# First attention of a 16-sequence block: cell tail moved into it, maxima halved on GpSimd, lags longer by two, layer norm one sequence ahead

## Chip, cores and metric

One NeuronCore of a Trainium2 chip runs the whole program. The metric is the device time of one execution in microseconds. Engines are named as in the profile: PE (TensorE matmul), PEld (its weight loads), DVE (VectorE), ACT (ScalarE), POOL (GpSimd), SP (SyncE, which issues most DMAs).

## The reference

Input x is (16, 512, 128). Two layers, each a layer norm followed by an attention and a second branch, both added to x:

```python
xn = layernorm(x)
x = x + attn0(xn) + cell0(xn)   # 16 heads of 8, causal softmax over 512 keys
#  cell0: c = ft*c + it*gt over the 16 sequences, then
#         h = tanh(xn @ wo.T + c_final @ uo.T + bo)
xn = layernorm(x)
x = x + attn1(xn) + moe(xn)     # attention across the 16 sequences with relative
                                # positions; 8 experts, one per token
```

The change touches only what leads to the first sum, and the second layer norm with its projections.

## The kernel before, in words

The program is a sequence of blocks, each with one instruction list per engine and a barrier behind it. Semaphores tie the engines together; the order in each list is that of the Python loops. Three blocks matter here.

*Projection block* (lines 223 to 434, 0 to 198 us). One round per sequence b: VectorE takes moments (`moments`, three ahead) and normalises (`normal`, two ahead), TensorE transposes and multiplies by the query, key, value, h and gate weights, ScalarE copies queries and keys out and splits them into bf16 parts with GpSimd, SyncE stores the parts to two stacks in HBM (L247). `PARTS` has two buffers, so ScalarE at L287 waits until the parts of sequence b - 2 are stored. The cell state C2 is carried from round to round (L356 to L360). `load_stacks` (L208 to L220) reads the stacks back into `QS` and `KS`, 12 DMAs for half the heads of one sequence. Before, behind the stores of b = 4 it is called four times in a row (sequences 0 and 1, both halves): 48 DMAs on SyncE's queue.

*First attention* (L439 to L659, 198 to 720 us). The work is cut into 384 steps u, 24 per sequence, in groups of 6 (one group of 4 heads). Two steps after each other have the same chunk c of the causal triangle: c = 0 (512 query columns), c = 2 (256), c = 1 (384 and 128). In step u TensorE computes `scores(u)` into one of two pairs of PSUM banks (so it waits for the reduction of step u - 2, L551), then `transposed_scores(u - LAG_S)`, and in every second step `values(u - LAG_V)`. VectorE reduces scores to row maxima (`NM`, L641). The maxima of a group are turned by TensorE (L606, `psN`), split by VectorE into a bf16 part and its bf16 remainder (L650, L652, `NP`), and written by SyncE as two extra rows into the stack of queries (L495); `transposed_scores` of the group waits for these DMAs (`max_in`). ScalarE takes the exponential (L622), GpSimd masks the diagonal blocks (L533). VectorE transposes the output of a group (L634, at LAG_O) and takes the reciprocal of the sums (L636), GpSimd scales (L511), and once per sequence VectorE transposes the scaled output (L658, at LAG_NORM).

*Layer norm block* (L684 to L797, 720 to 848 us). First the cell's part of h, `C2 @ uo`, is multiplied (L709) and copied (L781). Per sequence: GpSimd adds the output bias to X (L697), VectorE adds the cell's part to HX (L784), ScalarE takes the tanh (L755), TensorE multiplies the attention's output (L716, `psB`, two buffers), VectorE adds this and HX to X (L791, L793), takes moments (L92 to L97), waits for GpSimd's power (L206) and normalises (L100); TensorE transposes (L741) and projects (L725, L731), ScalarE copies out (L759 to L771).

## Time and profile before

| | us |
|---|---|
| median of 3 runs (lowest, highest) | 1573.54 (1571.67, 1577.91) |
| the profiled execution, and its span | 1578.02, 1576.3 |

| stretch (us) | PE busy | DVE busy | ACT busy | POOL busy | granted clock | DMA share |
|---|---|---|---|---|---|---|
| 0 to 198 | 153.32 | 116.62 | 98.76 | 102.80 | 0.93 | 0.40 |
| 198 to 720 | 459.37 | 471.95 | 361.79 | 238.34 | 0.96 | 0.19 |
| 720 to 848 | 90.46 | 86.38 | 53.94 | 36.24 | 0.88 | 0.01 |

The rest of the span, to 1576.3 us, is the second attention and the experts. The granted clock is a mean of TensorE's two levels, 1.0 (2.4 GHz) and 0.5 (1.2 GHz). A busy time says how full an engine is over a whole stretch, not what sets the stretch's length; for that the timelines have to be read, in which each row is one instruction or a merged run of them, with the idle time before it and what ended it.

### The profile page before, as it was taken

Reading aid. Unit: us, or ns where it says so; the run is one execution under the profiler, and the core shown is the slowest. Engines: PE = TensorE matmul, PEld = TensorE weight load, DVE = VectorE, ACT = ScalarE, POOL = GpSimd, SP = SyncE. Lnnn points to the kernel's source line nnn. Section 1 sums busy time; section 2 is a strip of 40 time slices with the busy share of each in tenths; the row PEclk is TensorE's granted clock in tenths of the full one; section 3 lists DMA queues with packets and bytes.
Section 4 is the critical chain, followed back from the end, with each engine's and each line's share of the span. In section 5 each row is a group of like instructions: output and inputs, shape, how many; then the busy total and the mean of one; then the engine's idle time right before and its main releaser. Section 6 shows DMA issues by size and latency. Waiting matters only on the chain. (4 is left out here: it accounts for less than half of the span.)

```text
span 1576.3 us, 27078 instructions
## 1 busy us (share of the span) xinstructions
PE 1240.5 (79%) x9698; PEld 574.0 (36%) x9698; DVE 1188.8 (75%) x1905; ACT 644.6 (41%) x1378; POOL 882.9 (56%) x1020
## 2 busy tenths in 40 slices
PE   5959868999989998985775575544896998699996
PEld 3525433333333333333542110001232333277664
DVE  5737579999999999975774999994798776255443
ACT  3526527777777777772443010200010000044442
POOL 4626534444444444443230678888685755467776
PEclk9979969999999999996997765655898999899998
DMA  3344331111212121200000110000000200222221
GB/s 90 105 128 115 97 128 49 57 50 56 58 48 61 46 63 44 62 3 7 1 0 8 38 48 23 0 1 1 0 0 27 102 27 27 54 67 74 74 72 36
DMA packets 72722, 76.73 MB, mean 49 GB/s; under 512 B 18241, under 2 KB 62991, under 8 KB 72463
## 3 DMA queue, kind: packets, MB, share of 16 engines
q1 hardware_dynamic: 63887, 62.36, 13.9%
q0 software_dynamic: 8704, 12.64, 2.7%
q8 instruction: 80, 1.31, 0.4%
q14 instruction: 51, 0.42, 0.1%
HBM read 44.99 MB, written 30.48 MB: 48 GB/s over the span
## 5 line engine op out<-in xcount | busy, mean ns | idle before, releaser
L622 ACT ACTIVATE BIG<-psST 128x512 f32<-128x512 f32 (+1 forms) x768 | 361.8, 523 | 161.5 <-PE psST L583 149.2
L641 DVE TENSOR_REDUCE NM<-psS 128x2 f32<-128x1024 f32 (+3 forms) x512 | 385.9, 804 | 27.4 <-PE psS L569 27.3
L533 POOL TENSOR_SCALAR_AFFINE_SELECT BIG<-BIG 128x256 f32<-128x256 f32 x512 | 201.9, 406 | 280.4 <-ACT BIG L622 280.1
L910 POOL TENSOR_TENSOR BIG<-BIG 128x2048 f32<-128x2048 f32 x32 | 170.3, 5324 | 86.5 <-DVE BIG L1070 86.5
L1070 DVE SCALAR_TENSOR_TENSOR BIG<-BIG,relv,psA 128x1024 f32<-128x1024 f32 (+1 forms) x144 | 160.2, 1158 | 67.4 <-PE psA L1131 66.2
L596 PE MATMUL psO<-BIG 128*32 128x512 f32 (+3 forms) x2048 | 180.0, 446 | 0.3 <-POOL BIG L533 0.2
L560 PE MATMUL psS<-BIG 48*128 48x512 bf16 (+3 forms) x1024 | 152.0, 312 | 33.6 <-DVE NM L641 20.1
L583 PE MATMUL psST<-BIG 50*128 50x512 bf16 (+3 forms) x1024 | 136.9, 305 | 33.7 <-ACT BIG L622 10.1
L1141 PE MATMUL psY<-BIG,WC 128*128 128x512 f32 x256 | 133.0, 646 | 22.7 <-POOL BIG L910 19.4
L905 POOL DMA_INDIRECT sorted_id<-uo_h,pos x64 | 111.3, 1739 | 19.5 <-issue 19.5
L560 PEld LDWEIGHTS psS<-BIG 48*128 48x128 bf16 x1024 | 50.1, 94 | 162.9 <-DVE NM L641 140.5
L565 PE MATMUL psS<-BIG 64*128 64x128 bf16 x1024 | 106.5, 223 | 0.0
L1115 PE MATMUL psA<-BIG,uo_h 128*32 128x512 f32 x256 | 55.6, 956 | 58.5 <-DVE BIG L1005 58.5
L902 POOL DMA_INDIRECT sorted_x<-HX,pos x64 | 77.1, 1204 | 43.5 <-DVE eb L989 24.3
L1265 PE MATMUL psGU<-OT_all,BIG 128*128 x288 | 99.4, 468 | 0.0
L1300 POOL DMA_INDIRECT BIG<-x_rows,BIG x72 | 73.5, 1020 | 38.9 <-issue 20.2
L569 PE MATMUL psS<-BIG 64*128 64x64 bf16 x1024 | 94.3, 191 | 0.0
L1310 POOL DMA_INDIRECT out<-BIG x72 | 73.4, 1019 | 29.8 <-issue 19.5
L1115 PE MATMUL psA<-PQ,uo_h 128*32 128x256 f32 x512 | 58.3, 540 | 35.8 <-DVE PQ L1005 32.9
L1141 PEld LDWEIGHTS psY<-BIG,WC 128*128 128x128 f32 x256 | 45.9, 199 | 107.5 <-issue 81.8
L945 ACT ACTIVATE BIG<-psY,bout 128x2048 f32<-128x2048 f32 x4 | 7.9, 1967 | 188.1 <-PE psY L1141 188.1
L1005 DVE SCALAR_TENSOR_TENSOR PQ<-BIG,relk 128x1024 f32<-128x1024 f32 (+3 forms) x88 | 81.4, 993 | 0.4
(167 smaller groups left out, 2160.9 us busy)
## 6 DMA issues: line engine op xcount, KB each, us to landing
q_stack<-BIG SPq DMA_DIRECT2D x32, 192.0 KB, 2.7
k_stack<-BIG SPq DMA_DIRECT2D x32, 192.0 KB, 2.9
BIG<-q_stack SPq DMA_DIRECT2D x64, 96.0 KB
BIG<-k_stack SPq DMA_DIRECT2D x64, 96.0 KB
sorted_x<-BIG SPq DMA_DIRECT2D x8, 576.0 KB, 5.5
BIG<-sorted_x SPq DMA_DIRECT2D x72, 64.0 KB
X<-in_x SPq DMA_DIRECT2D x16, 256.0 KB, 3.5
BIG<-q_stack SPq DMA_DIRECT2D x64, 64.0 KB
```

Source lines behind the costliest of these rows:

```text
L533: ins = nc.gpsimd.affine_select(block_of, block_of, [[0, 2], [1, P]], ALU.is_ge, 0.0, base=0, channel_multiplier=-1)
L560: nc.tensor.matmul(psS[:, 2 * (u % 2) + ab, c0:c1], QS[r, s, 2 * g + hp, qb * P:(qb + 1) * P], KS[r, s, 2 * g + hp, 0:(qb + 1) * P], start ...
L565: nc.tensor.matmul(psS[:, 2 * (u % 2) + ab, c1 - P:c1], EM[r, 0, :], EM[r, 2, :], start=False, stop=False)
L583: ins = nc.tensor.matmul(psST[:, (2 * v + ab) % 3, c0:c1], KS[r, s, 2 * g + hp, kb * P:(kb + 1) * P], QS[r, s, 2 * g + hp, q0:S], start=Tr ...
L596: ins = nc.tensor.matmul(psO[GW * h:GW * (h + 1), q0:S], VG[:, n % 2, kb, HG * g + h, :], PR[:, (v - 1 + h // 2) % PRING, h % 2, c0:c1], s ...
L622: nc.scalar.activation(PR[:, v % PRING, ab, 0:w], psST[:, (2 * v + ab) % 3, 0:w], ACT.Exp)\
L641: ins = nc.vector.tensor_reduce(NM[:, u // GU % 2, :, hp, qb], psS[:, 2 * (u % 2):2 * (u % 2) + 2, c0:c0 + (qb + 1) * P], AX.X, ALU.max, n ...
L905: pool.indirect_dma_start(sorted_id, bass.IndirectOffsetOnAxis(pos[:, j:j + 1], 0), idf[:, j:j + 1], None).then_inc(id_scattered, 16)
L910: nc.gpsimd.tensor_tensor(PV[:, k % 3, 0], PV[:, k % 3, 0], PV[:, k % 3, 1], ALU.add).then_inc(pv_added, 1)
L1070: ins = nc.vector.scalar_tensor_tensor(PV[:, k % 3, g, a0:a1, :], keys(VT1, k0 + 2 * (a0 - i0), a1 - a0), relv1[:, delta + MAXREL:delta + ...
L1115: ins = nc.tensor.matmul(psA1[32 * i:32 * i + 32, t % 4, s], heads1[:, r, :], (PQ0, PQ1)[half][:, r, i, :], start=(r == 0), stop=(r == 1))
L1141: ins = nc.tensor.matmul(psY1[:, i, :], wout[:, :], PV[:, k % 3, 0, i, :], start=(cc == 0), stop=(cc == HB - 1))
```

## The change

What it does, in the order of the program:

- Projection block: the four calls of `load_stacks` stand one each behind the stores of b = 6, 7, 8 and 9. At the end TensorE multiplies the final cell state by `uo_h` and VectorE copies it to `CU` (in C2).
- First attention: GpSimd adds `CU` to HX (behind mask 7 of a sequence), the output bias to X (behind 12) and HX to X (behind 18); ScalarE takes the tanh of HX (behind exponential 10).
- Maxima: GpSimd makes the bf16 part and the remainder of a group's maxima, three operations of 128x16 (`halve_maxima`, two groups ahead of its masks). One product of TensorE turns both parts (32 rows), one copy of VectorE takes them to `NP`. The product stands a step later (step 3 in place of 2) and in another bank, the copy a step later too.
- All lags (`LAG_S`, `LAG_V`, `LAG_O`, `LAG_NORM`) are larger by 2. A constant added to the negated maxima is gone.
- Layer norm block: the adds, tanh and product above are gone from it; moments are taken one sequence ahead of the normalisation, and `psB` has three buffers in place of two.

```diff
-LAG_S = 14
-LAG_V = 18
-LAG_O = 19
-LAG_NORM = 22
+LAG_S = 16
+LAG_V = 20
+LAG_O = 21
+LAG_NORM = 24
...
-                    if b == 4:
+                    if 6 <= b < 10:
+                        s, half = (b - 6) // 2, (b - 6) % 2
                         sp.wait_ge(stack_clear, 1)
-                        for s in range(2):
-                            sp.wait_ge(parts_stored[s], 64)
-                            for half in range(2):
-                                load_stacks(sp, s, s, half)
+                        sp.wait_ge(parts_stored[s], 64)
+                        load_stacks(sp, s, s, half)
...
+                dve.wait_ge(cu_ps, 1)
+                nc.vector.tensor_copy(CU, psVH[:, :, 0:D])
...
+                pe.wait_ge(c_ready, B + 1)
+                pe.wait_ge(vh_out, B)
+                for t in range(NST):
+                    ins = nc.tensor.matmul(psVH[:, t, 0:D], C2[:, t * P:(t + 1) * P], uo_h[:, :], start=True, stop=True)
+                ins.then_inc(cu_ps, 1)
...
+                sp.dma_start(ab_row[:, :], a["attn_bo"].to_broadcast([P, D])).then_inc(ab_in, 16)
...
+                def halve_maxima(j):
+                    m = NM[:, j % 2].rearrange("p a h q -> p (a h q)")
+                    pool.wait_ge(max_done, GU * (j + 1))
+                    if j:
+                        pool.wait_ge(nt_done, j)
+                    nc.gpsimd.tensor_copy(NH_[:, :], m).then_inc(n_halves, 1)
+                    pool.wait_ge(n_halves, 3 * j + 1)
+                    nc.gpsimd.tensor_copy(NB[:, 0], NH_[:, :]).then_inc(n_halves, 1)
+                    nc.gpsimd.tensor_tensor(NB[:, 1], m, NH_[:, :], ALU.subtract).then_inc(n_halves, 1)
+                halve_maxima(0)
+                halve_maxima(1)
                 for v in range(NALL):
...
+                    if v % GU == 1 and v // GU + 2 < NGB:
+                        halve_maxima(v // GU + 2)
+                    if v % BU == 7:
+                        nc.gpsimd.tensor_tensor(HX[:, v // BU], HX[:, v // BU], CU, ALU.add).then_inc(h_pre, 1)
+                    if v % BU == 12:
+                        nc.gpsimd.tensor_tensor(X[:, v // BU], X[:, v // BU],
+                                                ab_row[:, :].unsqueeze(1).to_broadcast([P, NST, D]), ALU.add).then_inc(x_bias, 1)
+                    if v % BU == 18:
+                        pool.wait_ge(h_tanh, v // BU + 1)
+                        pool.wait_ge(x_bias, v // BU + 1)
+                        nc.gpsimd.tensor_tensor(X[:, v // BU], X[:, v // BU], HX[:, v // BU], ALU.add).then_inc(x_h, 1)
...
-                    if u % GU == 4 and u >= GU:
-                        pe.wait_ge(n_split, u // GU * 2)
...
-                    if u >= GU and u % GU == 2:
+                    if u >= GU and u % GU == 3 and u // GU <= NGB:
                         pe.wait_ge(max_done, min(u - 1, NALL))
-                        nc.tensor.transpose(psN, NM[:, (u // GU - 1) % 2].rearrange("p a h q -> p (a h q)"), ident[:, :])\
-                          .then_inc(nt_done, 1)
+                        pe.wait_ge(n_halves, 3 * (u // GU))
+                        nc.tensor.transpose(psN, NB[:, :, :].rearrange("p t n -> p (t n)"), ident[:, :]).then_inc(nt_done, 1)
...
+                    if v % BU == 10:
+                        act.wait_ge(h_pre, n + 1)
+                        nc.scalar.activation(HX[:, n], HX[:, n], ACT.Tanh).then_inc(h_tanh, 1)
...
-                        nc.vector.tensor_scalar(NP[:, 0, :], psN, GAIN, None, ALU.add).then_inc(n_split, 1)
-                        dve.wait_ge(n_split, 2 * j + 1)
-                        nc.vector.scalar_tensor_tensor(NP[:, 1, :], psN, GAIN, NP[:, 0, :],
-                                                       ALU.add, ALU.subtract).then_inc(n_split, 1)
+                        nc.vector.tensor_copy(NP[:, :], psN).then_inc(n_split, 1)
...
-                    if n >= 2:
-                        pe.wait_ge(x1_ready, n - 1)
+                    if n >= 3:
+                        pe.wait_ge(x1_ready, n - 2)
...
+                moments(0)
                 for b in range(B):
                     if b + 1 < B:
-                        tanh_argument(b + 1)
...
+                        moments(b + 1)
+                    normal(b)
```

VectorE's list in one group of the first attention, before: L641 is a reduction, L650 and L652 the split, L634 and L636 the output's transposition and reciprocal.

```order
L641 TENSOR_REDUCE NM<-psS 128x2 [waits s_done] x2
L650 TENSOR_SCALAR NP<-psS 16x128 [waits max_in2,nt_done]
L652 SCALAR_TENSOR_TENSOR NP<-psS,NP 16x128 [waits n_split]
L641 TENSOR_REDUCE NM<-psS 128x2 [waits s_done] x3
L641 TENSOR_REDUCE NM<-psS 128x2
L641 TENSOR_REDUCE NM<-psS 128x2 [waits s_done]
L641 TENSOR_REDUCE NM<-psS 128x2
L634 STREAM_TRANSPOSE BIG<-psO 128x512 [waits scaled,pv_done]
L636 RECIPROCAL BIG<-BIG 128x16 [waits o_evac]
```

The same stretch now (L655 reduction, L646 and L648 transposition and reciprocal, L664 the copy, L669 the transposition of the scaled output, once per sequence):

```order
L655 TENSOR_REDUCE NM<-psS 128x2 [waits n_halves,s_done]
L655 TENSOR_REDUCE NM<-psS 128x2 [waits s_done]
L646 STREAM_TRANSPOSE BIG<-psO 128x512 [waits scaled,pv_done]
L648 RECIPROCAL BIG<-BIG 128x16 [waits o_evac]
L655 TENSOR_REDUCE NM<-psS 128x2 [waits s_done]
L664 CAST NP<-psS 32x128 [waits max_in1,nt_done]
L655 TENSOR_REDUCE NM<-psS 128x2 [waits s_done] x2
L655 TENSOR_REDUCE NM<-psS 128x2
L655 TENSOR_REDUCE NM<-psS 128x2 [waits s_done]
L655 TENSOR_REDUCE NM<-psS 128x2
L669 STREAM_TRANSPOSE OT_all<-BIG 128x512 [waits scaled]
```

The transposition and reciprocal moved from ahead of the two reductions over 1024 columns to behind them, and the split became one copy, a reduction later.

TensorE's list before, from the scores of step 3 of a group to those of step 4 (L560 to L569 scores, L583 transposed scores, L596 values, 256 columns):

```order
L560 MATMUL psS<-BIG 128x256 [waits max_done]
L560 MATMUL psS<-BIG 128x256
L565 MATMUL psS<-BIG 128x128 x2
L569 MATMUL psS<-BIG 128x64 x2
L583 MATMUL psST<-BIG 128x512 [waits exp_done]
L583 MATMUL psST<-BIG 128x512
L596 MATMUL psO<-BIG 32x256 [waits masked]
L596 MATMUL psO<-BIG 32x256 x3
L560 MATMUL psS<-BIG 128x384 [waits n_split,max_done]
```

The same place now (L569 to L578 scores, L616 the maxima's product, L592 transposed scores, L605 values, 512 columns):

```order
L569 MATMUL psS<-BIG 128x256 [waits max_done]
L569 MATMUL psS<-BIG 128x256
L574 MATMUL psS<-BIG 128x128 x2
L578 MATMUL psS<-BIG 128x64 x2
L616 MATMUL psS<-ident,NB 32x128 [waits n_halves,max_done]
L592 MATMUL psST<-BIG 128x384 [waits exp_done]
L592 MATMUL psST<-BIG 128x384
L592 MATMUL psST<-BIG 128x128 x2
L605 MATMUL psO<-BIG 32x512 [waits masked,o_evac]
L605 MATMUL psO<-BIG 32x512 x3
L569 MATMUL psS<-BIG 128x384 [waits max_done]
```

Between these two scores now stand the maxima's product and the values product over 512 columns, where before there was the one over 256.

## Rows read from the trace of the kernel before

**Rows 1.** Timeline of SyncE's queue, projection stage (start, duration, engine, line, operation, count, idle):
```profile
62.39 1.23 SPq L247 DMA_DIRECT2D q_stack<-BIG  x2
...
71.42 1.23 SPq L247 DMA_DIRECT2D q_stack<-BIG  x2
...
74.27 3.99 SPq L220 DMA_DIRECT2D BIG<-q_stack  x6
...
99.21 2.85 SPq L247 DMA_DIRECT2D q_stack<-BIG  x2
...
194.59 1.24 SPq L247 DMA_DIRECT2D k_stack<-BIG  x2
```
**Rows 2.** Timeline of ScalarE, projection stage:
```profile
111.46 0.69 ACT L287 ACTIVATE BIG<-psQ,BIG 128x512 f32<-128x512 f32 x1 [22.17 <-DMA k_stack<-BIG]
```
**Rows 3.** Timeline, VectorE's last operation of the projection stage:
```profile
192.16 1.46 DVE L360 SCALAR_TENSOR_TENSOR C<-BIG 128x512 f32<-128x512 f32 x1
```
**Rows 4.** Timeline of VectorE, one group of the first attention:
```profile
423.20 0.27 DVE L650 TENSOR_SCALAR NP<-psS 16x128 bf16<-16x128 f32 x1
...
423.71 1.27 DVE L641 TENSOR_REDUCE NM<-psS 128x2 f32<-128x512 f32 x2
425.32 2.48 DVE L641 TENSOR_REDUCE NM<-psS 128x2 f32<-128x768 f32 x4 [0.34 <-PE psS L569]
427.72 0.70 DVE L634 STREAM_TRANSPOSE BIG<-psO 128x512 f32<-128x512 f32 x1
...
428.63 2.29 DVE L641 TENSOR_REDUCE NM<-psS 128x2 f32<-128x1024 f32 x2
430.83 0.27 DVE L650 TENSOR_SCALAR NP<-psS 16x128 bf16<-16x128 f32 x1
```
**Rows 5.** Timeline of TensorE and its weight loads, the same group:
```profile
423.81 0.10 PEld L583 LDWEIGHTS psST<-BIG 50*128 50x128 bf16 x2 [0.24 <-ACT BIG L622]
...
424.13 0.64 PE L596 MATMUL psO<-BIG 128*32 128x256 f32 x8
...
428.80 1.06 PE L596 MATMUL psO<-BIG 128*32 128x512 f32 x8
...
430.15 0.28 PE L606 MATMUL psS<-ident,NM 128*16 128x128 f32 x1
```
**Rows 6.** Groups of GpSimd, 0 to 850 us (count, busy us, mean ns, idle before):
```profile
L533 POOL TENSOR_SCALAR_AFFINE_SELECT BIG<-BIG 128x256 f32<-128x256 f32 x512 | 201.9, 406 | 280.4 <-ACT BIG L622 280.1
...
L511 POOL TENSOR_TENSOR BIG<-BIG 128x128 f32<-128x128 f32 x64 | 25.9, 405 | 1.9 <-DVE BIG L636 1.9
...
L697 POOL TENSOR_TENSOR X<-X,ab_row 128x512 f32<-128x512 f32 x16 | 20.2, 1264 | 5.8 <-DMA bias<-in_in_bias_v 5.8
L206 POOL TENSOR_TENSOR rstd<-rstd 128x4 f32<-128x4 f32 x16 | 16.3, 1017 | 76.7 <-DVE rstd L97 76.7
```
**Rows 7.** Timeline of the layer norm stage, one round, and an earlier projection:
```profile
744.73 5.47 PE L731 MATMUL psP<-XT,WP 128*128 128x512 f32 x6
...
764.59 0.69 DVE L784 TENSOR_TENSOR HX<-HX,C 128x512 f32<-128x512 f32 x1
764.61 0.66 PE L741 MATMUL psA<-ident,HX 128*128 128x128 f32 x4 [1.86 <-DVE HX L100]
...
765.91 2.82 PE L731 MATMUL psP<-XT,WP 128*128 128x512 f32 x6
...
768.57 1.05 PE L716 MATMUL psB<-WC,OT_all 128*128 128x128 f32 x8
...
769.37 2.06 DVE L100 TENSOR_SCALAR HX<-X,mv,rstd 128x128 f32<-128x128 f32 x4 [1.13 <-POOL rstd L206]
771.46 0.69 DVE L784 TENSOR_TENSOR HX<-HX,C 128x512 f32<-128x512 f32 x1
```
**Rows 8.** Timeline, first product and last copy of the layer norm stage:
```profile
724.97 2.08 PE L709 MATMUL psCU<-uo_h,C 128*128 128x128 f32 x8 [7.29 <-DMA bias<-in_in_bias_v]
...
846.66 0.69 ACT L763 ACTIVATE BIG<-psP,bias 128x512 f32<-128x512 f32 x1 [0.17 <-PE psP L731]
```

More of the change, by code:

```diff
@@ L85, in linker @@
     return link, at, lambda: state["n"]
-def layer_norm(nc, link, stats, mv, rstd, var_ready, wait_rstd, src, dst):
-    for t in range(4):
-        ins = nc.vector.bn_stats(stats[:, t, :], src(t))
-    link(ins, apart=True)
-    for t in range(4):
-        ins = nc.vector.bn_aggr(mv[:, t, :], stats[:, t, :])
-    link(ins)
-    nc.vector.tensor_scalar(rstd[:, 0, :], mv[:, :, 1], EPS, None, ALU.add).then_inc(var_ready, 1)
-    wait_rstd()
-    for t in range(4):
-        ins = nc.vector.tensor_scalar(dst(t), src(t), mv[:, t, 0:1], rstd[:, 1, t:t + 1], ALU.subtract, ALU.mult)
-    return ins
 def program(nc, a, out):
@@ L639, in _ @@
                         dve.wait_ge(s_done, u + 1)
+                        if u % GU == 0 and u >= 2 * GU:
+                            dve.wait_ge(n_halves, 3 * (u // GU - 1))
                         for qb, c0 in CHUNKS[c]:
@@ L644, in _ @@
                         ins.then_inc(max_done, 1)
-                    if u >= GU and u % GU == 1 and u // GU <= NGB:
+                    if u >= GU and u % GU == 2 and u // GU <= NGB:
                         j = u // GU - 1
@@ L733, in _ @@
                 output(0)
+                output(1)
                 for b in range(B):
-                    if b + 1 < B:
-                        output(b + 1)
+                    if b + 2 < B:
+                        output(b + 2)
                     pe.wait_ge(xs_ready, b + 1)
@@ L778, in _, with moments @@
                 link, at, count = linker(dve, c_dve)
-                dve.wait_ge(c_in, 16 * 5)
-                dve.wait_ge(cu_ps, 1)
-                link(nc.vector.tensor_copy(CU[:, :, :], psCU[:, :, :]))
-                def tanh_argument(n):
-                    nc.vector.tensor_tensor(HX[:, n], HX[:, n], CU[:, :, :], ALU.add).then_inc(hs_pre, 1)
-                tanh_argument(0)
+                def moments(b):
+                    k = b % 2
+                    dve.wait_ge(y_ps, b + 1)
+                    nc.vector.tensor_tensor(X[:, b], psB[:, b % 3], X[:, b], ALU.add).then_inc(x1_ready, 1)
+                    dve.wait_ge(x1_ready, b + 1)
+                    if b >= 2:
+                        dve.wait_ge(xs_ready, b - 1)
+                    for t in range(4):
+                        ins = nc.vector.bn_stats(stats1[:, k, t, :], X[:, b, t, :])
+                    link(ins)
+                    for t in range(4):
+                        ins = nc.vector.bn_aggr(mv1[:, k, t, :], stats1[:, k, t, :])
+                    link(ins)
+                    nc.vector.tensor_scalar(var1[:, k, :], mv1[:, k, :, 1], EPS, None, ALU.add).then_inc(var_ready, 1)
@@ L786, in _, with normal @@
+                def normal(b):
+                    k = b % 2
+                    dve.wait_ge(rstd_ready, B + b + 1)
+                    for t in range(4):
+                        ins = nc.vector.tensor_scalar(HX[:, b, t, :], X[:, b, t, :], mv1[:, k, t, 0:1], rstd1[:, k, t:t + 1],
+                                                      ALU.subtract, ALU.mult)
+                    ins.then_inc(xs_ready, 1)
+                moments(0)
                 for b in range(B):
                     if b + 1 < B:
-                        tanh_argument(b + 1)
```

72 lines of the change are left out of this document (22 added, 50 removed).

## The prediction

> **What bounds the kernel now.** I read the busy time by stage first, then the timelines of the three stages that the change touches; everything behind them (from about 848 us on) is the same code and is left out of the sum.
>
> In the projection stage (0 to 198 us) the timeline of SyncE's queue shows one hole. A round lasts 9.03 us (q stores at 62.39 and 71.42), but behind the stores of sequence 4 stand 48 loads of the stacks, which SyncE issues from 74.27 on, and the q store of the next sequence goes out at 99.21 [rows 1]. ScalarE, which needs that buffer again, sits idle for 22.17 us until 111.46 [rows 2]. So the stage is bound by a chain between engines in its ordinary rounds, and once by SyncE's queue.
>
> In the first attention (198 to 720 us) VectorE is nearly full, but not everywhere. The reader is to follow one group of six steps from 423.20 to 430.83, 7.63 us [rows 4]. Three pieces run without a gap: two steps of reductions over 768 columns from 425.32 to 427.72 (2.40), transposition and reciprocal to 428.63 (0.91), and two reductions over 1024 columns to 430.83 (2.20). The fourth, from 423.20 to 425.32 (2.12), holds the two operations that split the maxima and two small reductions, and ends with 0.34 of idling for TensorE. So this piece is set by TensorE, which behind the end of the last wide reduction does scores, transposed scores and the small values product before the next scores [rows 5]. Taking an operation off VectorE there gives nothing by itself; it has to be asked what TensorE does in that piece.
>
> In the layer norm stage (720 to 848 us) it is VectorE's chain: TensorE has work from 764.61 to about 769.6 in a round, and waits 1.86 for the normalised tile [rows 7]. VectorE itself waits 1.13 in each round for GpSimd's power.
>
> **Projection stage: the loads in four parts.** The four quarters of 12 loads go behind the stores of sequences 6, 7, 8 and 9. A quarter costs (99.21 - 74.27) / 4 = 6.2 us of SyncE, a round's stores 74.27 - 71.42 = 2.85, and a load of X some 0.5 [rows 1]: 9.5 us in a round of 9.03. The lateness adds up to about 0.5 x 4 = 2 us, and then goes away in the rounds behind. Bounds: no stall at all, or, if each store behind a quarter takes as long as the one behind all 48 loads did (99.21 to 111.46, 12.25 us, against the 9.03 of a round), 3.2 x 4 = 13 us [rows 1, 2]. I take 2, since the queue builds up over a quarter only, and there is slack of a round. Stage: -22.2 + 2 = **-20**, between -22 and -9.
>
> The products for the cell's part of h (with their copy) now end this stage. They start when VectorE's last state update ends, 192.16 + 1.46 = 193.6 [rows 3]. Eight half products like those at 768.57 take 1.05 at full clock [rows 7], a copy of 512 columns 0.69 like L784 [rows 7], so about 195.5; the last store is issued at 194.59 + 1.24 [rows 1] and has yet to land. I cost it at 0; without that cover it is 1.8.
>
> **First attention.** Edits, per group of six steps:
> - VectorE loses one of two split operations (together 423.71 - 423.20 = 0.51) and keeps one copy of some 0.3.
> - The lags grow by two. The output transposition and its reciprocal (0.91) thereby move into the piece that TensorE sets, and the large values product (1.06 for eight) takes the place of the small one (0.64) there, while the maxima's product (0.28) moves in as well [rows 5].
>
> The piece set by TensorE then lasts 2.12 + (1.06 - 0.64) = 2.54, and with the maxima's product up to 2.82. Ahead of the transposed scores the weight loads waited 0.24 for ScalarE [rows 5], which covers nearly all of the 0.28; I add 0.05: 2.59. VectorE alone would need there 0.91 + 1.27 + 0.3 = 2.48 [rows 4], so TensorE still decides, by 0.1. The rest of the group is 2.40 + 2.20 = 4.60. Sum 7.19 against 7.63: -0.44. Against that stands the second transposition (of the turned output), once in four groups and of 128x512 like the one at 427.72, so 0.70 [rows 4]: before, it lay beside the 0.34 of idling, now it stands between reductions, some 0.4 more, 0.1 per group; and ScalarE's exponentials, which have less air, 0.05. Net -0.29 for about 62 groups: -18. Two more steps of filling and draining, 7.19 / 6 = 1.2 each, +2.4, and one more DMA issue of 0.4 ahead of the first maxima, +0.4, less about 1 for steps that now fit under the first DMA wait. **-16**; I take **-15**. Bounds: -28 (0.44 in each group and nothing against it); and +3, if the 0.28 counts in full and ScalarE takes another 0.2.
>
> The covers: GpSimd gets three small operations per group. Bounds of one: 0.405 is what a 128x128 multiplication takes, and 1.02 a 128x4 power [rows 6]. These are plain casts and a subtraction of 128x16, so I take at most 0.4 each, 1.2 per group. Per block of four groups come two adds of 1.26 and a third like them [rows 6]. GpSimd then has 8 x 0.406 + 0.405 + 1.2 + 0.95 = 5.8 us in a group of 7.2: hidden, behind it four steps of lag. The tanh, some 0.6 once in four groups on ScalarE, is in the 0.05. If GpSimd's cover is gone, the price is a rival below. The removed wait of TensorE for the split is nothing: the reduction it also waits for stands behind the split on VectorE.
>
> **Layer norm stage.** VectorE's round is 764.59 to 771.46, 6.87. It loses two adds (0.72 each with its gap) and the wait of 1.13, which now lies under the next tile's moments: 4.3. TensorE's round: transposes and router 765.91 - 764.61 = 1.30, projections 2.66 (to 768.57), output product 1.0: 4.96 [rows 7]. So TensorE becomes the bound. Start at 724.97 as before [rows 8]. First output at half clock 1.8; moments 2.2 (4.3 less the 2.1 of the normalisation), the second moments 2.2, normalisation 2.1: the first tile is there at 733.3, and three output products are done. Left are 13 x 1.0 + 16 x 3.96 = 76.4. The row at 744.73 shows projections at half clock, 5.47 where 2.8 stand later [rows 7]; I allow 10 us of half clock, so 5 more, and ScalarE's last copy 0.9: end at 815.6. Before, it is 846.66 + 0.69 = 847.35 [rows 8]. -31.8, and for a spell or two at half clock **-29**. Bounds: -34; and -15, if the wait for the power stays and VectorE needs 5.9 in a round.
>
> **Sum.** -20 - 15 - 29 = -64. The profiled execution took 1578.0 us (its span 1576.3 and some 1.7 around it), so 1514 for it; the median of the runs is 4.5 lower, hence **1509.5 us**, I say 1510.
>
> **The rivals.**
> *A, the attention gives nothing (0.15).* The piece set by TensorE grows by the 0.28 in full and by ScalarE's waits, and the group stays at 7.6. For it: TensorE is 90% busy there already. Against it: 0.24 of waiting ahead of the transposed scores. 1525 us.
> *B, the loads or GpSimd hold two stages back (0.15).* Stores late by 3.2 in four rounds, -9 in place of -20; or the layer norm stage keeps VectorE as its bound, -15 in place of -29. In the rows at 769.37 four normalising operations take 2.06 while GpSimd's add runs beside them [rows 7]. After, the power of the next tile stands beside them in place of the add. The Trainium skill (SBUF — State Buffer, section Who interferes with whom) says that a VectorE instruction in its two-port mode and a GpSimd instruction block each other for the whole instruction, so that the 2.06 would stay although the add is gone. By that rule VectorE's round is still 4.3 to 4.6, below TensorE's 4.96, unless the power also starts late. One of the two: about 1522; both: 1535.
> *C, GpSimd becomes the bound of the attention (0.04), slower than before.* Place: the halving of the maxima ahead of their product. If each of the three small operations costs what the power does (1.02 for 128x4), they take 3.05, GpSimd has 3.65 + 3.05 + 0.95 = 7.65 in a group, and its wait for the group's last maximum, with masks queued behind it, comes on top (up to a step, 1.2): 8.8 a group, +1.2 x 64 = +75, total 1574 - 49 + 75 = 1600. It decides from a group of 8.4 on, that is some 2.7 for the three.
> *D, the change doesn't show (0.03):* TensorE falls to half clock in the layer norm stage for good, 16 x 9.5 = 152, which eats the other two gains: 1570.
>
> **Chances.** Forecast 0.63. Its own range is 1495 to 1522. The range reaches over A and B and leaves out C, D and the outer bounds: 1492 to 1538. What a measurement can tell from no change is about 0.5%, 8 us. Faster by more: 0.63 + 0.15 + 0.15 = 0.93; same 0.03; slower 0.04.
>
> **What would show it.** SyncE's rows with q stores every 9 to 9.5 us and no ScalarE wait above 3 us in the first 180 us; VectorE's group at 7.1 to 7.4 us, with its idling still for scores; the three halving rows on GpSimd below 0.4 each; TensorE without waits for the normalised tile, rounds near 5 us, and the layer norm stage some 92 us long. Wrong would be: ScalarE waits of 3 us and more behind each quarter, VectorE waiting for the maxima's product, or a layer norm round above 5.5 us.

## The result and the profile after

The changed kernel takes **1504.58 us** (median of 4 runs, 1501.46 to 1507.19) against 1575.72 (4 runs, 1571.67 to 1578.57) for the kernel before on the same chip: a ratio of 0.9558, 95% interval 0.9522 to 0.9594. 1510 was forecast. The profiled execution took 1501.46 us, its span is 1499.7.

Three stages and the rest of the span, each from the first DMA issue of its block to that of the next one (us). The attention is counted in both kernels from the load of `WC`; in the changed one a DMA of 0.4 us stands ahead of it and falls to the projection stage.

| | projection | first attention | layer norm | rest |
|---|---|---|---|---|
| before | 198.5 | 521.8 | 127.4 | 728.6 |
| after | 179.8 | 501.2 | 91.2 | 727.5 |
| difference | -18.7 | -20.6 | -36.2 | -1.1 |
| forecast | -20 | -15 | -29 | 0 |

Stretches of the changed kernel (busy us and instructions of PE, PEld, DVE, ACT, POOL, granted clock, DMA share, GB/s), which stand beside the table of before:

```profile
0.00:179.30 179.30, 151.07 (x458) 81.96 (x458) 120.15 (x291) 99.19 (x174) 102.38 (x87) 0.98 0.44 118
179.30:680.90 501.60, 437.49 (x6208) 187.85 (x6208) 455.15 (x720) 368.12 (x784) 324.34 (x836) 0.97 0.19 57
680.90:772.00 91.10, 83.34 (x416) 58.35 (x416) 49.89 (x224) 45.29 (x81) 16.51 (x16) 0.91 0.01 3
```

GpSimd's busy time in the attention rose from 238 to 324 us, VectorE's there fell from 472 to 455 and in the layer norm stage from 86 to 50. In that last stage TensorE is now busy for 83 of 91 us. The rest of the span is the same code in every run; in the profiles of the experiments that leave nothing out it lasts 725 to 733 us, so a single profile's lengths carry some us of their own. These sums say who became fuller; the rows below say why the stages became shorter.

*Projection stage.* SyncE's queue (start, duration) and then ScalarE, changed kernel, to be laid beside [rows 1, 2]:

```profile
91.60 3.97 SPq L198 DMA_DIRECT2D BIG<-q_stack  x6
...
98.22 1.29 SPq L225 DMA_DIRECT2D q_stack<-BIG  x2
...
107.70 0.40 SPq L205 DMA_DIRECT2D X<-in_x  x1
108.91 1.28 SPq L225 DMA_DIRECT2D q_stack<-BIG  x2
...
119.57 1.28 SPq L225 DMA_DIRECT2D q_stack<-BIG  x2
```
```profile
117.30 0.69 ACT L264 ACTIVATE BIG<-psQ,BIG 128x512 f32<-128x512 f32 x1 [1.65 <-DMA k_stack<-BIG]
...
128.23 0.69 ACT L264 ACTIVATE BIG<-psQ,BIG 128x512 f32<-128x512 f32 x1 [3.54 <-DMA k_stack<-BIG]
...
138.70 0.69 ACT L264 ACTIVATE BIG<-psQ,BIG 128x512 f32<-128x512 f32 x1 [3.42 <-DMA k_stack<-BIG]
```

The one wait of 22.17 [rows 2] is gone. In its place stand three, 8.61 together. The q store behind the first quarter comes 9.5 us after its forerunner (88.75 to 98.22), as forecast; the next ones come 10.69, 10.66, 10.93 and 10.65 us after one another, and the two behind these (7.76 and 7.43) make up for some of it.

SyncE is not late with its stores in these longer rounds: it is done with its list at 107.70 + 0.40 = 108.10, issues its q store only at 108.91, and stands idle for 1.5 and 1.8 us ahead of the next two. It waits for the parts that GpSimd makes. VectorE and then GpSimd in that round, changed kernel:

```profile
104.51 0.87 DVE L294 BATCH_NORM_STATS2 BIG<-X 128x6 f32<-128x128 f32 x4 [2.31 <-DMA X<-in_x]
```
```profile
106.08 1.39 POOL L349 TENSOR_TENSOR BIG<-BIG,rstd 128x4 f32<-128x4 f32 x1 [4.74 <-DVE BIG L299]
107.44 2.49 POOL L365 TENSOR_TENSOR BIG<-BIG 128x512 bf16<-128x512 f32 x2
```

The load of X stands behind the quarter in SyncE's list. It comes late, VectorE's moments (L294) wait for it, GpSimd's power (L349) for the moments, and the power stands in GpSimd's list ahead of the operations that make the parts (L365). VectorE has four such waits, 2.31, 2.81, 3.08 and 2.80 us. The kernel before has the same chain once, and the wait is longer than the one in [rows 2]:

```profile
109.51 0.87 DVE L317 BATCH_NORM_STATS2 BIG<-X 128x6 f32<-128x128 f32 x4 [24.64 <-DMA X<-in_x]
```

*Attention.* VectorE, one ordinary group and the place where once in four groups the turned output is transposed (L669):

```profile
409.07 0.70 DVE L646 STREAM_TRANSPOSE BIG<-psO 128x512 f32<-128x512 f32 x1
...
409.98 0.63 DVE L655 TENSOR_REDUCE NM<-psS 128x2 f32<-128x512 f32 x1
410.53 0.26 DVE L664 CAST NP<-psS 32x128 bf16<-32x128 f32 x1
...
411.69 4.75 DVE L655 TENSOR_REDUCE NM<-psS 128x2 f32<-128x768 f32 x6 [0.30 <-PE psS L578]
416.35 0.70 DVE L646 STREAM_TRANSPOSE BIG<-psO 128x512 f32<-128x512 f32 x1
...
421.37 0.70 DVE L669 STREAM_TRANSPOSE OT_all<-BIG 128x512 f32<-128x512 f32 x1
```

A group lasts 416.35 - 409.07 = 7.28, against 7.63 in [rows 4]. Groups run 7.25, 7.28, 7.28, 7.88 through nearly the whole stage; the long one has L669. TensorE in the piece that it sets (here of the group before), and GpSimd's halving of the maxima:

```profile
402.23 0.28 PE L616 MATMUL psS<-ident,NB 128*32 128x128 f32 x1
402.48 0.39 PE L592 MATMUL psST<-BIG 50*128 50x384 bf16 x4
402.80 1.07 PE L605 MATMUL psO<-BIG 128*32 128x512 f32 x8
403.80 0.34 PE L569 MATMUL psS<-BIG 48*128 48x384 bf16 x2
```
```profile
414.50 0.20 POOL L522 CAST NH_<-NM 128x16 bf16<-128x16 f32 x1
...
414.92 0.22 POOL L525 TENSOR_TENSOR NB<-NM,NH_ 128x16 f32<-128x16 f32 x1
```

*Layer norm stage.* One round on TensorE, then on VectorE, to be laid beside [rows 7]:

```profile
711.72 1.05 PE L714 MATMUL psB<-WC,OT_all 128*128 128x128 f32 x8
...
713.86 2.82 PE L729 MATMUL psP<-XT,WP 128*128 128x512 f32 x6
716.52 1.05 PE L714 MATMUL psB<-WC,OT_all 128*128 128x128 f32 x8
```
```profile
708.01 0.69 DVE L774 TENSOR_TENSOR X<-psB,X 128x512 f32<-128x512 f32 x1 [1.57 <-PE psB L714]
...
710.14 1.11 DVE L790 TENSOR_SCALAR HX<-X,mv,rstd 128x128 f32<-128x128 f32 x4
```

TensorE has no wait in its round of 716.52 - 711.72 = 4.80. VectorE waits for it, 1.57 in each round, where before TensorE waited 1.86 for VectorE.

### The profile page after: what moved, and what is told of

Read it like the earlier page. It is cut to its first block and busy times, and to the rows that moved or that the text cites. A ratio compares the mean times of both kernels' runs of the same rounds, so it can differ in the third digit from the quotient of the medians.

```text
span 1499.7 us, 27313 instructions
## 1 busy us (share of the span) xinstructions
PE 1214.4 (81%) x9696; PEld 567.7 (38%) x9696; DVE 1139.2 (76%) x1809; ACT 643.0 (43%) x1378; POOL 945.3 (63%) x1244
## 5 line engine op out<-in xcount | busy, mean ns | idle before, releaser
L655 DVE TENSOR_REDUCE NM<-psS 128x2 f32<-128x1024 f32 (+3 forms) x512 | 387.7, 807 | 25.0 <-PE psS L578 24.9
L569 PE MATMUL psS<-BIG 48*128 48x512 bf16 (+3 forms) x1024 | 152.1, 312 | 37.5 <-DVE NM L655 28.5
L605 PE MATMUL psO<-BIG 128*32 128x512 f32 (+3 forms) x2048 | 178.6, 444 | 0.6 <-POOL BIG L533 0.6
L592 PE MATMUL psST<-BIG 50*128 50x512 bf16 (+3 forms) x1024 | 135.5, 302 | 27.0 <-ACT BIG L631 22.8
L569 PEld LDWEIGHTS psS<-BIG 48*128 48x128 bf16 x1024 | 50.0, 94 | 160.9 <-DVE NM L655 132.8
L902 POOL DMA_INDIRECT sorted_x<-HX,pos x64 | 72.1, 1127 | 43.4 <-DVE eb L989 24.2
L578 PE MATMUL psS<-BIG 64*128 64x64 bf16 x1024 | 94.5, 192 | 0.0
L1310 POOL DMA_INDIRECT out<-BIG x72 | 73.4, 1019 | 29.6 <-issue 20.4
```

What stands on the lines that cost most here:

```text
L569: nc.tensor.matmul(psS[:, 2 * (u % 2) + ab, c0:c1], QS[r, s, 2 * g + hp, qb * P:(qb + 1) * P], KS[r, s, 2 * g + hp, 0:(qb + 1) * P], start ...
L592: ins = nc.tensor.matmul(psST[:, (2 * v + ab) % 3, c0:c1], KS[r, s, 2 * g + hp, kb * P:(kb + 1) * P], QS[r, s, 2 * g + hp, q0:S], start=Tr ...
L605: ins = nc.tensor.matmul(psO[GW * h:GW * (h + 1), q0:S], VG[:, n % 2, kb, HG * g + h, :], PR[:, (v - 1 + h // 2) % PRING, h % 2, c0:c1], s ...
L655: ins = nc.vector.tensor_reduce(NM[:, u // GU % 2, :, hp, qb], psS[:, 2 * (u % 2):2 * (u % 2) + 2, c0:c0 + (qb + 1) * P], AX.X, ALU.max, n ...
L1310: pool.indirect_dma_start(rows, bass.IndirectOffsetOnAxis(ids.bitcast(I32)[:, n:n + 1], 0), YB[:, n % 4, :], None, bounds_check=B * S - 1, ...
```

## Experiments

Each was run beside the kernel before on one chip; the ratio is to that kernel, with its 95% interval.

### The loads of the stacks

*The changed kernel with the 48 loads in one piece again.*

```diff
-                    if 6 <= b < 10:
-                        s, half = (b - 6) // 2, (b - 6) % 2
+                    if b == 4:
...
+                        for s in range(2):
+                            sp.wait_ge(parts_stored[s], 64)
+                            for half in range(2):
+                                load_stacks(sp, s, s, half)
```

> The changed kernel with the 48 loads of the stacks once more all behind the stores of sequence 4. Theory (the queue of SyncE is the whole of the projection stage's gain): ScalarE waits some 22 us once, the three waits of 1.7 to 3.5 us go, the stage lasts 198 us in place of 179, and the time is that of the changed kernel plus 18 to 19 us, 1523. Rival (a part of the 19 us comes from the start of the trace or from the cell's product moved there): plus 14 or less, 1518.

Measured: 1520.94 us, 0.9668 (0.9637 to 0.9699). The projection stage is 200.5 long. VectorE waits 25.4 us for X there and ScalarE 22.87 for the stores, each in one place. The attention takes 506.6 in this profile, though nothing was changed in it: its end ran at the lower clock level (0.50 from 687 to 704 us), as told below at LAG_NORM = 28.

*The kernel before with the loads in four parts*, the same lines the other way round.

> The kernel before with this part of the change alone: the four quarters of loads behind sequences 6 to 9. Theory: minus 18 to 19 us, 1557, with three ScalarE waits of 2 to 4 us. Rival (the parts do not add up): the rest of the kernel takes some of it back, minus 12 or less.

Measured: 1557.99 us, 0.9907 (0.9873 to 0.9942); projection stage 179.5. So the split is worth 16.4 us in both kernels (1520.94 - 1504.58, and 1574.4 - 1557.99), each to within some 5 us by the intervals, and no help or harm between it and the rest of the change shows.

*The changed kernel with the loads in eight parts of 6 DMAs*, behind sequences 5 to 12.

```diff
-                    if 6 <= b < 10:
-                        s, half = (b - 6) // 2, (b - 6) % 2
+                    if 5 <= b < 13:
+                        s, half, which = (b - 5) // 4, (b - 5) // 2 % 2, (b - 5) % 2
...
-                        load_stacks(sp, s, s, half)
+                        load_stacks(sp, s, s, half, (which,))
```

> The changed kernel with the loads of the stacks in eight parts of 6 DMAs behind the stores of sequences 5 to 12, in place of four parts of 12. Theory 1, the stall left over is SyncE's lateness behind each quarter (rounds of 10.7, ScalarE waits of 1.65, 3.54 and 3.42): a part then costs 3.1 us, a round of SyncE 6.5, below the 9.03 of a round, the waits vanish and the whole is 3 to 4.5 us shorter, about 1501. Theory 2, the load's bytes slow the stores, however they are split: the same waits, spread over more rounds, and no change (1505).

Measured: 1500.81 us, 0.9522 (0.9496 to 0.9548). SyncE's queue, with one of the parts:

```profile
98.16 1.25 SPq L225 DMA_DIRECT2D q_stack<-BIG  x2
...
100.99 4.08 SPq L198 DMA_DIRECT2D BIG<-q_stack  x6
...
107.19 1.28 SPq L225 DMA_DIRECT2D q_stack<-BIG  x2
...
116.22 1.25 SPq L225 DMA_DIRECT2D q_stack<-BIG  x2
```

The q stores are 9.03 or 9.04 apart, as if nothing were loaded. None of VectorE's waits for X and none of ScalarE's waits for the stores is left, and the stage lasts 175.8, 4.0 less. The same bytes are loaded, so what counts is how much of the loading stands in one round.

The expectation's first theory has the right number and not the right cause. SyncE was not behind with its stores (it stood idle ahead of three of them); the load of X came late, by two terms. The loads of X issued between 95 and 135 us (the last number is the median from issue to landing), in the changed kernel and in the one with eight parts:

```profile
X<-in_x SPq DMA_DIRECT2D x5, 256.0 KB, 7.4
```
```profile
X<-in_x SPq DMA_DIRECT2D x5, 256.0 KB, 3.5
```

Behind the first quarter X is issued at 97.78, 6.2 later than a round without loads would have it (82.50 + 9.03), and lands 6.7 after that in place of 3.4: together 9.5 late. In the round before, X had landed 7.2 ahead of its use (82.50 + 3.4 against 93.08). What is left, 2.3, is VectorE's wait of 2.31. By this estimate neither term alone would have been too long. Over whole runs the difference of the two kernels (3.8 us) is about as large as the intervals; the stage's own length carries the finding.

### The attention: lags, order and the split

*The kernel before with the longer lags alone.*

```diff
-LAG_S = 14
-LAG_V = 18
-LAG_O = 19
-LAG_NORM = 22
+LAG_S = 16
+LAG_V = 20
+LAG_O = 21
+LAG_NORM = 24
```

> The kernel before with the four lags larger by two, nothing else. Theory A (the lags carry most of the attention's gain, since they move the output transposition into the piece that TensorE sets, and let the disturbed groups of 8.0 to 9.7 us pass): the ordinary group falls from 7.63 to 7.2 to 7.4 us and the time by 15 to 20 us, to 1557. Theory B (the two split operations on VectorE are what counts): the ordinary group stays at 7.6 or more; only the disturbed groups go, minus 2 to 6 us, 1571.

Measured: 1574.71 us, 1.0013 (0.9982 to 1.0045), attention 520.0: no change, though the output's transposition moved as in the changed kernel. Two things cancel. The groups disturbed by the maxima's DMAs go (see below, where the attention's forecast is gone over), but the ordinary group falls only from 7.63 to 7.59, and the one with the turned output's transposition grows from 7.81 to 8.17. The timeline of VectorE shows what the lags alone leave standing:

```profile
411.96 0.28 DVE L650 TENSOR_SCALAR NP<-psS 16x128 bf16<-16x128 f32 x1
412.27 0.28 DVE L652 SCALAR_TENSOR_TENSOR NP<-psS,NP 16x128 bf16<-16x128 f32 x1
412.48 0.70 DVE L634 STREAM_TRANSPOSE BIG<-psO 128x512 f32<-128x512 f32 x1
...
414.89 2.49 DVE L641 TENSOR_REDUCE NM<-psS 128x2 f32<-128x768 f32 x4 [0.28 <-PE psS L569]
```

The two split operations stand ahead of the transposition. This one empties `psO`, for which the values product over 512 columns waits (`o_evac`); behind that product come the scores, and behind these the next reduction. From the end of the wide reductions the piece lasts 414.89 - 411.96 = 2.93, in the changed kernel 411.69 - 409.07 = 2.62. The waits of the values product between 300 and 600 us say the same, first in this kernel, then in the changed one:

```profile
  DVE BIG L634: 11.8, 39
```
```profile
  DVE BIG L646: 1.7, 8
```

11.8 / 39 = 0.30 us each time, and the two pieces differ by 0.31.

*The changed kernel with the old lags*, the same four lines back.

> The changed kernel with the four lags back at 14, 18, 19 and 22. Theory A (lags carry the gain): the group rises to 7.6 us or more, since GpSimd's halving waits for the last maximum with masks queued behind it and less lag to hide in: plus 15 to 30 us, 1520 to 1535. Theory B (VectorE's lost operation is the gain): the group stays at about 7.4, the time within 4 us of 1504.6.

Measured: 1535.5 us, 0.978 (0.9743 to 0.9816); attention 533.6, 32 us longer, 6.5 of them from the 61st group on, where the clock is at its lower level (0.50 from 690 to 710 us). The ordinary group is 7.68. So the new order is no good without the lag. VectorE:

```profile
405.44 2.88 DVE L655 TENSOR_REDUCE NM<-psS 128x2 f32<-128x1024 f32 x3
408.68 0.28 DVE L664 CAST NP<-psS 32x128 bf16<-32x128 f32 x1 [0.36 <-PE psS L616]
...
410.42 2.48 DVE L655 TENSOR_REDUCE NM<-psS 128x2 f32<-128x768 f32 x4 [0.86 <-PE psS L578]
```

With the transposition back ahead of the wide reductions, nothing but two small reductions and the copy lies in TensorE's piece, and VectorE waits there, 0.86 for scores alone. The expectation's reason, GpSimd's halving, does not show: TensorE's wait summary from 210 to 680 us lists no wait for it.

*The changed kernel with the split back on VectorE*, at the copy's new place, and with nothing of it on GpSimd.

```diff
-                halve_maxima(0)
-                halve_maxima(1)
...
-                        nc.tensor.transpose(psN, NB[:, :, :].rearrange("p t n -> p (t n)"), ident[:, :]).then_inc(nt_done, 1)
+                        nc.tensor.transpose(psN, NM[:, (u // GU - 1) % 2].rearrange("p a h q -> p (a h q)"), ident[:, :])\
+                          .then_inc(nt_done, 1)
...
-                        nc.vector.tensor_copy(NP[:, :], psN).then_inc(n_split, 1)
+                        nc.vector.tensor_scalar(NP[:, 0, :], psN, 1.0, None, ALU.mult).then_inc(n_split, 1)
+                        dve.wait_ge(n_split, 2 * j + 1)
+                        nc.vector.scalar_tensor_tensor(NP[:, 1, :], psN, 1.0, NP[:, 0, :],
+                                                       ALU.mult, ALU.subtract).then_inc(n_split, 1)
```

> The changed kernel with the maxima split on VectorE again, by two operations at the place of its one copy (behind the reduction of step 2, so behind the output transposition); GpSimd halves nothing. Theory C (what counts is that no split stands between the last wide reduction and the output transposition, for which the large values product waits): VectorE's piece grows by 0.25 to some 2.7 us, just over TensorE's, the group goes from 7.28 to 7.3 or 7.4, the time by plus 1 to 6 us, 1506 to 1511. Theory B (VectorE's lost operation is the gain): the group rises by 0.3, plus 18 to 20 us, 1523.

Measured: 1506.09 us, 0.9558 (0.9537 to 0.9578). The groups are again 7.24, 7.28 and 7.88, though VectorE has an operation more: its wait summary from 230 to 640 us lists none for scores, so the operation only fills the 0.30 that it idles per group in the changed kernel. Some groups are longer (7.3 to 7.9), VectorE waits six times for the maxima's DMAs (2.4 us in all), and the attention lasts 503.8, 2.6 more. In whole runs the halving on GpSimd, for which the change has the most code, brings nothing that can be measured. Together with the two runs ahead, what counts is that no split stands between the last wide reduction and the transposition, and that the transposition stands in that piece at all. The maxima's product also moved by a step, and TensorE no longer waits for the split; no run tries these two alone.

*The changed kernel with two unused powers of 128x4 in each halving*, so that the halving takes 403.93 + 0.22 - 401.56 = 2.59 us by the timeline of GpSimd.

```diff
                     nc.gpsimd.tensor_copy(NB[:, 0], NH_[:, :]).then_inc(n_halves, 1)
+                    nc.gpsimd.tensor_tensor(PW[:, 0, :], rstd[:, 2, :], rstd[:, 2, :], ALU.pow)
+                    nc.gpsimd.tensor_tensor(PW[:, 1, :], rstd[:, 2, :], rstd[:, 2, :], ALU.pow)
```

> The changed kernel with two powers of 128x4 between the casts and the subtraction of each halving, so that a halving takes 0.6 + 2 x 1.02 = 2.7 us of GpSimd. It tests rival C of the prediction, which put the turning point to slower than before at 2.7 us. By its sum GpSimd has 3.65 + 2.7 + 0.95 = 7.3 us in a group, and waits for the group's last maximum: the group at 7.9 to 8.4, plus 30 to 60 us, 1535 to 1565, TensorE waiting for the halves ahead of the maxima's product. Rival (the two groups of lead hide it still): the group stays below 7.5, plus 5 us or less.

Measured: 1549.4 us, 0.9826 (0.9799 to 0.9852), a mean group of 8.04. The wait summary of TensorE, 230 to 640 us (total, times, longest), names the price:

```profile
PE psS L619 <- POOL NB L528: 28.8, 38, 1.0
```

So the mechanism of rival C is real and costs 45 us at 2.6 us of halving, but even then the changed kernel stays faster than the one before.

*The changed kernel with LAG_NORM = 28 in place of 24.*

> The changed kernel with LAG_NORM = 28 in place of 24, so that the transposition of the turned output, once in four groups, stands in the piece of the group where VectorE idles 0.30 for scores, and not between the wide reductions. Theory 1, in its place now it costs its whole length (groups 7.25, 7.28, 7.28, 7.88): the fourth group falls to about 7.6, 16 x 0.3 = 4 to 5 us less, about 1500. Theory 2, it adds to the piece that is nearly full on VectorE (0.91 + 1.27 + 0.26 + 0.70 = 3.14 against 2.62) and pushes the scores back there by as much as it saves: 7.8 to 7.9, no change.

Measured: 1503.79 us, 0.9549 (0.9525 to 0.9574). VectorE, in a group with the turned output's transposition:

```profile
424.61 0.69 DVE L669 STREAM_TRANSPOSE OT_all<-BIG 128x512 f32<-128x512 f32 x1
425.24 4.70 DVE L655 TENSOR_REDUCE NM<-psS 128x2 f32<-128x768 f32 x6
```

It fills the idle 0.30, since the next reduction starts without a wait, and makes that piece 0.25 longer (422.37 to 425.24, 2.87): groups of 7.50, 7.26, 7.29 and 7.28 in place of 7.25, 7.28, 7.28 and 7.88, which is 0.36 less per four groups. That is 5 us over 56 groups. But the stage is not shorter (503.4 against 501.2). Up to the 61st group it is 3.0 ahead, since some groups are disturbed (8.45 and 8.14 the longest; four waits for DMAs of the maxima, 2.5 us). From there to its end it takes 25.7 in place of 20.4, and this is not the later transposition, which follows the last `L646` after 1.52 us in both. It is the clock: from 664 to 680 us TensorE's granted clock is 0.50 (1.2 GHz) here, with TensorE busy for 13.44 us, and 1.00 (2.4 GHz) in the changed kernel, with 10.30 busy. In the 24 us ahead of it TensorE was busy for 20.12. The same end at about 0.5 shows with eight parts and this lag together, and also with the loads in one piece and without the tail, which both have LAG_NORM = 24; so it can't be put down to this edit, and what decides it stays open. The layer norm stage is 88.1 long in this profile, 3 less than in the changed kernel. So the local gain is real, and one profile of the stage can't show it.

*Both edits, eight parts and LAG_NORM = 28.*

> Both edits together, the loads in eight parts and LAG_NORM = 28. If both theories 1 hold, 7 to 9 us below the changed kernel, about 1497; if only that of the loads holds, about 1501; if neither, 1505.

Measured: **1497.94 us**, 0.9501 (0.9478 to 0.9524), the fastest here: 6.6 us below the changed kernel and 2.9 below the eight parts alone. The last 2.9 lie inside the intervals, so whether the later turn adds to it stays open.

### Layer norm stage and tail

*The changed kernel with moments and normalisation in turn.*

```diff
-                moments(0)
                 for b in range(B):
-                    if b + 1 < B:
-                        moments(b + 1)
+                    moments(b)
                     normal(b)
```

> The changed kernel with the moments of a sequence right ahead of its normalisation, not one sequence ahead. Theory (TensorE's round of 4.80 us is the bound, and VectorE with the wait for the power has 2.2 + 1.2 + 1.15 = 4.6): no change, the stage within 2 us of 91.2, and the first tile even 2 us earlier. Rival (the wait for the power, 1.13 to 1.2 us, shows up in each round, as an outer bound of the prediction had it): plus 8 to 17 us.

Measured: 1508.78 us, 0.9572 (0.9542 to 0.9602), layer norm stage 92.0. VectorE waits 1.12 for the power in each round again, and its round (710.28 to 714.92, 4.64 us) is still no longer than TensorE's 4.80. So the order of moments is worth nothing that shows here. What shortened VectorE's round, by the rows, was that two adds left it (1.4) and that its normalisation went from 2.06 to 1.11, as GpSimd's bias addition no longer runs beside it. That is an account by rows: no run puts the adds back, or the third buffer of `psB`.

*The changed kernel without the tail in the attention.*

```diff
-                    if v % BU == 7:
-                        nc.gpsimd.tensor_tensor(HX[:, v // BU], HX[:, v // BU], CU, ALU.add).then_inc(h_pre, 1)
...
-                    if v % BU == 10:
-                        act.wait_ge(h_pre, n + 1)
-                        nc.scalar.activation(HX[:, n], HX[:, n], ACT.Tanh).then_inc(h_tanh, 1)
```

> The changed kernel without the three adds of GpSimd and the tanh of ScalarE in the first attention: the cell's part of h and the output bias are left out. Theory (they are hidden): the groups stay at 7.28 and 7.88, the time within 3 us of 1504.6. Rival (GpSimd's adds of 1.27 us delay masks and so the values product, or the tanh delays the transposed scores): the groups fall by 0.1 or more, minus 6 us or more.

Measured: 1504.99 us, 0.9563 (0.9538 to 0.9588). The kernel leaves the cell's part of h and the output bias out, and gains nothing by it: the groups stay at 7.28 and 7.88, so in the attention the tail is hidden. The profile is of less use for whole lengths: its attention takes 507.4 us, as its end ran at the lower clock level, and the code behind the layer norm, which computes with other values there, 717.7.

*The changed kernel with one addition of 128x512 zeros on GpSimd ahead of each power.*

```diff
+                    nc.gpsimd.tensor_tensor(ZRO[:, :], ZRO[:, :], ZRO[:, :], ALU.add).then_inc(zro_ready, 1)
                     nc.gpsimd.tensor_tensor(rstd1[:, b % 2, :], var1[:, b % 2, :], rstd[:, 2, :], ALU.pow).then_inc(rstd_ready, 1)
```

> The changed kernel with one more GpSimd operation per sequence in the layer norm stage: an addition of 128x512 zeros, put ahead of the power, so that it runs beside VectorE's normalisation of the sequence before. Theory 1, a large GpSimd operation holds VectorE back while a small one does not: the normalisation rises from 1.11 to about 2.05 us, as it was beside the bias add before the change; VectorE's round is then 2.2 + 2.05 + waits = 4.3 to 4.6, the power comes 1.3 later, TensorE's round stays within 4.8 to 5.1 and the whole at 1503 to 1509. Theory 2, what slowed the normalisation before the change was the power or the instruction's own place: it stays at 1.11. Rival in time: the late power shows as VectorE waiting, rounds of 5.5 and more, +11 us.

Measured: 1506.98 us (2 runs), 0.9561 (0.9521 to 0.9601). The groups of the normalisation, 700 to 772 us (count, busy, mean ns, idle before), in this kernel, in the one with moments in turn, and in the changed one:

```profile
L794 DVE TENSOR_SCALAR HX<-X,mv,rstd 128x128 f32<-128x128 f32 x56 | 25.5, 516 | 0.4 <-POOL rstd L708 0.4
```
```profile
L790 DVE TENSOR_SCALAR HX<-X,mv,rstd 128x128 f32<-128x128 f32 x56 | 15.6, 342 | 15.7 <-POOL rstd L704 15.7
```
```profile
L790 DVE TENSOR_SCALAR HX<-X,mv,rstd 128x128 f32<-128x128 f32 x52 | 14.4, 340 | 0.1
```

With nothing beside them the operations take 342 ns, with the power beside them 340, with the addition beside them 516 (four of them 1.87 us). TensorE's round stays at 4.79, and the cost falls into VectorE's wait, 0.8 in place of 1.57.

## Why the forecast came out, and where its steps did not hold

**Projection, -20 forecast, -18.7 measured.** The 22.17 us wait went. The size of what stays was wrong: 2 us were forecast, it is 4.0 by the run with eight parts, which removes it. The step that failed is the lateness of a round with a quarter of the loads: it was put at 0.5 us each, from SyncE's issue time alone, and holds for the first quarter (9.5); behind it the rounds last 10.7 to 10.9. The sum had no term for what lands late while a quarter is under way. The load of X lands 7.4 after its issue in place of 3.5 and the store of the keys 4.9 in place of 3.1 (medians between 95 and 135 us, against eight parts). X is the one on the chain. The forecast had read the hole of the kernel before off ScalarE's buffer and its 22.17; VectorE's 24.64 for X, which goes the same way through SyncE's queue, was left out. The forecast also named ScalarE waits of 3 us and more as a sign against it, and two of these (3.54 and 3.42) are there. Against the -16.4 that whole runs give, the stage's length says a little more; 0.74 of it lies already ahead of the first load (q stores at 61.65 and 62.39), outside the edit. The cell's product and its copy at the end of the stage (174.54 to 176.4, ahead of the attention at 179.37) cost nothing, as forecast.

**Attention, -15 forecast, -20.6 measured.** The piece that TensorE sets was put at 2.59 and is 2.62; the group at 7.19 and is 7.28, since VectorE's other pieces take 4.66 and not 4.60. The turned output's transposition costs 0.60 once in four groups (7.88 against 7.28), and cost 0.18 before (7.81 against 7.63): 0.42 more, where 0.4 was forecast. The mean of four regular groups fell from 7.675 to 7.42, 0.255 each against 0.29 forecast, so some 14 us over 56 groups. A term was missing: groups disturbed by the maxima's DMAs. From the 5th to the 60th group the mean was 7.772 before, 0.097 above the regular one, and is 7.40 after. In the wait summary (230 to 640 us) of the kernel before these are the rows, for TensorE and VectorE; the changed kernel has none:

```profile
PE psST L583 <- DMA BIG<-NP: 3.5, 7, 1.2
```
```profile
DVE NP L650 <- DMA BIG<-NP: 1.3, 2, 0.8
```

These are 4.8 us of waits, by the group means 0.097 x 56 = 5.4, and they are most of the 5.6 by which the stage beat its forecast. The other terms nearly cancel: the ordinary groups gave 2.2 less than the 18 forecast (0.255 x 62 = 15.8), and all that stands outside the groups cost 0.6 and not 3 (with the rounding from -16 to -15). In the kernel before with longer lags TensorE has none of these waits either, and they come back with the old lags (4.6 us in 5). The forecast had rightly said that an operation less on VectorE gives nothing by itself. But it laid the gain on the transposition's move by the lags, and the lags alone are worth nothing in the total. It overlooked that the split stands ahead of the transposition in that piece and so holds up the values product: the gain needs the longer lag and the split out of the way, both. Its upper bound of +3 is also too low: with the 0.1 and 0.05 per group that the forecast itself counts, its terms give about +10.

**Layer norm stage, -29 forecast, -36.2 measured.** TensorE became the bound, as forecast. Each size was a little too careful. A round is 4.80 and not 4.96 (16 x 0.16 = 2.6). The first tile is transposed 7.5 us after the first product (691.97 - 684.46), not 8.3. The normalisation was priced at 2.1, and is 1.11 (that is in the 7.5). The 2.8 kept back for a further spell or two at half clock were not needed, and the stage's first product starts 3.5 us into the block in place of 4.7. Together 2.6 + 0.8 + 2.8 + 1.2 = 7.4. The granted clock shows how short the low spell is now, by windows of the changed kernel (columns as above):

```profile
691.00:701.50 10.50, 9.21 (x29) 6.81 (x30) 6.99 (x32) 2.15 (x5) 3.08 (x3) 0.51 0.00 0
701.50:772.00 70.50, 69.65 (x364) 47.24 (x362) 38.67 (x172) 42.93 (x76) 12.39 (x12) 1.00 0.00 1
```

The 10 us of half clock which the sum allowed are these, and after 701.5 the clock is full to the end. Where such a spell falls differs from run to run: in the profiles of the experiments on the changed kernel this stage takes 88.1 to 94.2 us. Before, it was 0.53 from 733 to 751, with TensorE busy for 11.57 of 18 us.

**The rivals.** *A* did not occur: TensorE's piece took the maxima's product in (2.62). *B* did not occur either. Its page had to be weighed: the Trainium skill (SBUF — State Buffer, section Who interferes with whom) says that a VectorE instruction in its two-port mode and a GpSimd instruction block each other for the whole instruction. No row shows whether the four operations here run in that mode. If they do, the traces agree in kind for the addition (1.11 to 1.87 us beside one of 1.04), and not for the power of 128x4: it takes 1.03 us, begins 0.17 behind the normalisation, and this lasts 1.11 all the same. The measurement decides, and 2.06 was no bound here. *C*'s condition did not hold: the small operations take 0.20, 0.20 and 0.22, within the forecast's own bound of 0.4, and not the power's 1.02. Its sum was too high as well: for 2.6 it gives a group of 3.65 + 2.6 + 0.95 + 1.2 = 8.4, the turning point, but the mean group is 8.04 and the whole still 25 us below the kernel before. *D* did not occur.

So the total is nearer than its terms, and some of that is luck: the projection's miss and the median's go one way, the attention's and the layer norm's the other. The stages of the two profiled executions differ by 76.6 us, not 64: one is 1 us short of its forecast, the others go 6, 7 and 1 beyond it. The mechanisms of the layer norm stage held, those of the projection and the attention in part. The medians differ by 71.1, since the profiled execution of before lies 2.3 above its median and that of after 3.1 below; the median was put 5.4 too high.

## To carry to other kernels

An operation taken off the fullest engine gives nothing where another engine ends the piece; ask which operation in its list the other engine waits for, and put that one first. A lag and an order are one decision: the longer lag alone gave nothing, and the new order with the old lag ended 31 us behind the two together. Loads put into a queue should come in parts that fit the slack of what stands behind them (here some 3.1 us of loads in a round of 9.03, not 6.2), and that is not only the next store: the load of X behind them was the one that came too late. Where two engines wait in the same hole, both waits should be followed back before one is called the cause.

## What the chip showed that was not expected

- GpSimd's plain operations on 128x16 take 0.20 to 0.22 us, while a power of 128x4 takes 1.02, and 1.39 in the projection stage.
- Four normalising operations of VectorE take 1.11 us alone and beside that power, and 1.87 beside an addition of 128x512.
- An issue of SyncE takes 0.6 to 0.7 us for a store or a load of the q stack (six in 3.8 to 4.1), and 0.35 to 0.43 for a load of the k stack (six in 2.1 to 2.6).
- The last 16 us of the attention ran at a granted clock of 1.00 in some profiles and of about 0.5 in others, which makes the stage some 5 us longer.
